# Tile 1's weighed x of the state-space layer laid out in the buffer of the projected rest

## The chip, the cores and the metric

The kernel runs on the 8 cores of one Trainium2 chip. Each core executes the same program on its own half of one of 4 sequences; the cores exchange nothing. The metric is the device time of the slowest core in microseconds. A core has five engines with queues of their own: TensorE (PE, matmuls), VectorE (DVE), ScalarE (ACT), GpSimd (POOL) and SyncE (SP, which here issues the DMAs). Each works through its queue in order and waits on semaphores for the others.

## What is computed

The reference is one layer of a hybrid network: a Mamba block, a feed-forward layer with 8 experts, a second state-space block (SSD, in chunks of 32 tokens), and the feed-forward layer again, each on the layer-normalised x and added to it. The change concerns the SSD block:

```python
x_raw = silu(x_raw)                                  # 64 heads of 8
xh = x_raw.reshape(b, Tt, N_HEADS, HEAD_DIM)
x_gamma = xh * lam[..., None]
x_beta = x_shift * ((1.0 - lam) * alpha)[..., None]
y = _ssd_chunked(x_gamma, A, B_mat, C_mat, dt) + _ssd_chunked(x_beta, A, B_shift, C_mat, dt)
y = y.reshape(b, Tt, D_INNER)
y = _rms_norm(y) * silu(z)
return y @ W_out
```

## The kernel before

**Tiles.** A core holds 512 tokens as 4 tiles of 128: two of the prefix (the sequence's first half, or zeros) and two of its own, for which alone an output is written. The loops over `m` in `phase_ssd_ffn` run over the two own tiles, which this document calls tile 0 and tile 1. Each tile has 4 chunks of 32 tokens (`c`), and the 512 inner columns are treated as 4 groups of 128 (`g` or `j`), 4 heads at a time (`i`).

**Order of the work.** The program is written by hand: each engine's queue is the order of the calls at the end of its block (`sequence(m)` for TensorE), and the semaphores are set by hand. Nothing schedules it anew.

**The rest.** In front of the block the layer's input is projected. The columns that are neither z nor x (B, C, dt, lambda and theta, 288 per token) go to a buffer `rest` of 4 x 288 float32 per partition. ScalarE and VectorE read it up to `norm_bc` (line 2374 and on); after that nothing does.

**The weighed x.** VectorE multiplies the x of a tile by a weight per head (`weigh_inside`, line 2412, two halves `b` for each tile) and lays the product out in `xgw[m]`. SyncE then spreads it over the diagonal blocks of `xbd`, which lies in the shared region (`spread_inner`, line 1862): 16 DMAs for each tile, each from 32 partitions of 512 bytes and each counting 16 on the semaphore `s_inner`. All 16 are issued one behind the other. Tile 0 is laid out in `y`, tile 1 in `y2`. Both are buffers that get their own contents only later: `y` the result of a tile before its norm, `y2` the squares of it.

**Who waits for the transfers.** TensorE needs `xbd` for the products inside a chunk (`earlier_tokens`, lines 2017 to 2028, matmuls at line 2024): it waits until `s_inner` has counted tile 0, or both tiles, before the first group of a tile. VectorE's `combine(0)`, which writes `y`, waits for tile 0's transfers (line 2496). ScalarE's `square(0)` (lines 2258 to 2263), which writes `y2`, waits at line 2261 for the transfers of both tiles.

**The stretch around the change.** While it works on tile 1, TensorE finishes tile 0. In `sequence(1)` at `j == 2` its queue holds, in this order: the decays of the last group (line 2001), four transposes of states (`turn_prev`, line 2060), the tail of tile 0 (line 2082, y times the output weights, and line 2085, the sum of squares as matmuls with a column of ones, which waits for `s_y2`), the own token of tile 1 (`own_token`, line 2014), and then `earlier_tokens(1, 0)` and `(1, 1)` (line 2024). Behind them stand the other transposes, `earlier_tokens(1, 2)` and `(1, 3)`, the transposes of the normalised rows for the feed-forward layer (line 454), and `earlier_chunks(1)` (line 2070), on which VectorE's `combine(1)` (line 2497) waits. VectorE takes the sum of squares of tile 0 further: it updates x, takes its statistics and normalises it (line 584). ScalarE's queue there is `decay(1, 2)` (line 2248), `square(0)` (line 2263), `take_prev(1, 0)` (line 2256), `decay(1, 3)`.

Of the kernel before, what the change touches and what calls it, by code (L numbers as in the profile page):

```python
# [45 lines left out]
def wait_if(eng, sem, count):  # L46

    if count > 0:
        eng.wait_ge(sem, count)
# [1546 lines left out]
def phase_ssd_ffn(nc, sems, x_res, ident, keep, weights, scale, const, primer, ffn, s_out, out):  # L1596
# [9 lines left out]
    DI = w["W_out"].shape[0]  # L1606
    HP = DI // H
# [3 lines left out]
    NC = P // Q  # L1611
    NQ = P // Q
    HG = H // NQ
    NG = DI // P
    NM = NT - TB
# [7 lines left out]
    with ExitStack() as ctx:  # L1623
        def sb(name, shape, dt=F32):
            return ctx.enter_context(nc.sbuf_tensor("s_" + name, shape, dt))
# [4 lines left out]
        def sem(name):  # L1630
            return sems.enter_context(nc.semaphore("s_" + name))
# [17 lines left out]
        rest = sb("rest", [P, NT, REST])  # L1649
# [40 lines left out]
        pT = zn[:].rearrange("p (i t) d -> p i (t d)", i=NC // 2)  # L1690
        y = sb("y", [P, NG, P])
        y2 = sb("y2", [P, NG, P])
        xgw = [home[:].rearrange("p g t -> p (g t)").rearrange("p (i g q b) -> p i g q b", i=NQ, q=HP, b=2) for home in (y, y2)]

        gT = bsq[:].rearrange("p a n -> p (a n)").rearrange("p (g t) -> p g t", g=NG)
        ms = sb("ms", [P, 1])
# [41 lines left out]
        s_inner = sem("x_spread_over_diagonal")  # L1738
# [441 lines left out]
        def _(act):  # L2180
# [76 lines left out]

            def square(m):
                act.wait_ge(s_y, m + 1)
                if m == 0:  # L2260
                    act.wait_ge(s_inner, 16 * NC * NQ * NM)
                wait_if(act, s_tail, m)
                nc.scalar.activation(y2[:], y[:], ACT.Square).then_inc(s_y2, 1)

# [24 lines left out]
            for m in range(NM):  # L2289
                for j in range(ST):  # L2290
                    decay(m, j)
                    if j == 2 and m > 0:
                        square(m - 1)
                    if (m, j) == (NM - 1, ST - 1):
                        primer.load(act, ACT.Silu)
                    if j >= 2:
                        take_prev(m, j - 2)
            ffn.take_zT(act, F0)
            square(NM - 1)
            ffn.silu(act, F0, 0)  # L2300
            ffn.tanh(act, F0)
# [276 lines left out]
def hybrid_block(nc, ins, keep_dram, out):  # L2578
    with ExitStack() as ctx:
        x_res = ctx.enter_context(nc.sbuf_tensor("x_res", [P, NT, D], F32))  # L2580
        ident = ctx.enter_context(nc.sbuf_tensor("ident", [P, P], F32))
        keep = ctx.enter_context(nc.sbuf_tensor("keep_factor", [P, 1], F32))
        s_out = ctx.enter_context(nc.semaphore("out_stored"))
        s_keep = ctx.enter_context(nc.semaphore("keep_loaded"))
        a = {n[len("L0_attn_a_"):]: v for n, v in ins.items() if n.startswith("L0_attn_a_")}
        s = {n[len("L0_attn_b_"):]: v for n, v in ins.items() if n.startswith("L0_attn_b_")}
        f = {n[len("L0_ffn_"):]: v for n, v in ins.items() if n.startswith("L0_ffn_")}
        bias = FfnBiases(nc, ctx, f)
        primer = Primer(nc, ctx)
        scale = Scales(nc, ctx)  # L2590
        weights = FfnWeights(nc, ctx, f)

        ffn = Ffn(nc, ctx, [[0, 1], [2, 3], [2], [3]], x_res, ident, bias, weights, scale,
                  n_few=2 * weights.E // weights.EB)
        with ExitStack() as before_ffn2:
            with ExitStack() as before_ssd:
                region = before_ffn2.enter_context(nc.sbuf_tensor("shared_region", [P, (NDA + NHS + NHC) * KD * TH], F32))
                ssd = SsdWeights(nc, before_ffn2, before_ssd, ctx, s)
                const = SsdConstants(nc, ctx, region, ssd, ident)
                split = WeightSplit(nc, before_ssd, ctx, weights, ssd, scale)  # L2600

                def load_later(sp):
                    weights.load(sp)
                    ssd.load(sp)

                phase_mamba_ffn(nc, ctx, x_res, ident, keep, keep_dram, s_keep, a, a["x"], load_later, bias, split,
                                ssd, region, const, primer, ffn)
            phase_ssd_ffn(nc, ctx, x_res, ident, keep, ssd, scale, const, primer, ffn, s_out, out)
# [33 lines left out]
```

## Time and profile before

| | us |
|---|---|
| median of 3 runs | 236.69 |
| the runs | 236.12, 236.69, 243.58 |
| the profiled execution | 236.91 |
| span of its slowest core (core 1) | 235.1 |
| spans of the other cores | 232.4 to 234.5 |

The span is the time from a core's first to its last instruction; the time of an execution is some 2 us more. In the profile, busy times are those of one core. PE's busy time stands at 84% of the span, VectorE's at 75%, ScalarE's at 49%, GpSimd's at 40%. Times within the trace are microseconds from the span's start. A row of the timeline has start, duration, engine, line, operation, output and inputs, and in square brackets the idle time before it with what ended it. The granted clock of TensorE is a share of 2.4 GHz: 1.00 is that level, 0.50 is 1.2 GHz, and what lies between is a mean over both.

### The profile page before, as it was taken

What the parts mean: (1) busy time and instruction counts of PE and PEld (TensorE: products, weight loads), DVE (VectorE), ACT (ScalarE), POOL (GpSimd) and SP (SyncE); (2) the same over time, 40 slices, a digit from 0 to 9 for tenths busy, and PEclk for the clock granted to TensorE, in tenths of its full rate; (3) what the DMA queues carried; (4) which work ended last, traced back from release to release, by engine and by line L of the source; (5) the groups of instructions that cost most, each with busy time, mean ns of one, the idle gap of its engine ahead of it and who ended that gap; (6) DMA issues with size and microseconds to landing.
All of it is one profiled execution on the core that took longest, in us unless ns stands there. A gap on an engine that the chain in (4) does not pass through costs nothing. (4 is left out here: it accounts for less than half of the span.)

```text
span 235.1 us, 3662 instructions; the slowest of 8 cores (232.4 to 235.1 us)
## 1 busy us (share of the span) xinstructions
PE 197.4 (84%) x1246; PEld 131.1 (56%) x1246; DVE 176.8 (75%) x409; ACT 115.5 (49%) x217; POOL 93.9 (40%) x138
## 2 busy tenths in 40 slices
PE   7998999774765897989899997799898995998981
PEld 7985776231221453433467465647687994964650
DVE  2256999999999979999888767559999392276442
ACT  8134899990597515632053442578722215224240
POOL 7137347754444445556185522211398000002111
PEclk9999999999557599999999999999999999799998
DMA  4899593420202100300000000000021120000000
GB/s 91 228 280 271 153 234 69 143 106 0 89 0 89 53 36 1 89 0 0 3 0 0 0 4 0 1 3 0 6 25 17 21 23 9 3 0 1 3 22 22
DMA packets 18861, 12.32 MB, mean 52 GB/s; under 512 B 11926, under 2 KB 17562, under 8 KB 18842
## 3 DMA queue, kind: packets, MB, share of 16 engines
q1 hardware_dynamic: 18842, 12.08, 19.1%
q8 instruction: 10, 0.16, 0.3%
q14 instruction: 9, 0.07, 0.1%
HBM read 11.25 MB, written 0.29 MB: 49 GB/s over the span
## 5 line engine op out<-in xcount | busy, mean ns | idle before, releaser
L936 POOL TENSOR_TENSOR shared_region<-shared_region,m_c_sb 128x512 f32<-128x512 f32 x31 | 39.3, 1267 | 19.0 <-DVE shared_region L1384 17.4
L1062 PE MATMUL m_yps<-shared_region,ident 128*128 128x512 f32 x64 | 38.7, 692 | 3.9 <-DVE m_g L1394 3.5
L1234 ACT ACTIVATE shared_region<-m_delta,m_a_neg 128x256 f32<-128x256 f32 x64 | 27.5, 497 | 9.4 <-DVE shared_region L1384 6.9
L1062 PEld LDWEIGHTS m_yps<-shared_region,ident 128*128 128x128 f32 x64 | 13.9, 222 | 8.8 <-issue 5.0
L676 DVE SCALAR_TENSOR_TENSOR f_acc<-f_s,f_gate,f_acc 128x256 f32<-128x256 f32 x30 | 15.0, 500 | 2.5 <-ACT f_s L545 1.5
L545 ACT ACTIVATE f_s<-m_front,scale_back 128x512 f32<-128x512 f32 x12 | 8.3, 688 | 17.0 <-PE m_front L496 17.0
L1384 DVE TENSOR_TENSOR_SCAN shared_region<-shared_region,m_carry,m_Bps 128x256 f32<-128x256 f32 x22 | 15.8, 740 | 0.9
L1052 PE MATMUL m_Bps<-m_bc,m_sel 96*128 96x512 bf16 x22 | 9.4, 437 | 7.7 <-DVE shared_region L1384 7.7
L1373 DVE TENSOR_TENSOR m_Bps<-m_u,m_Bps 128x512 f32<-128x512 f32 x22 | 14.9, 676 | 0.0
L1384 DVE TENSOR_TENSOR_SCAN shared_region<-shared_region,m_Bps 128x256 f32<-128x256 f32 x22 | 14.1, 673 | 0.8
L493 PE MATMUL m_front<-f_parts,f_zh 128*128 128x512 f16 x48 | 14.3, 379 | 0.0
L1823 POOL TENSOR_TENSOR s_rr<-s_ms,shared_region 128x1 f32<-128x1 f32 x2 | 1.1, 547 | 28.0 <-DVE s_ms L2508 28.0
L1052 PEld LDWEIGHTS m_Bps<-m_bc,m_sel 96*128 96x128 bf16 x22 | 2.2, 104 | 17.7 <-DVE shared_region L1384 16.7
L932 POOL COPY m_carry<-shared_region 128x2 f32<-128x2 f32 x16 | 3.0, 186 | 19.7 <-DVE shared_region L1384 19.7
L65 PE MATMUL m_turn_bank<-ident 128*128 128x128 f32 x44 | 8.4, 371 | 1.6 <-POOL ident L906 1.6
L2470 DVE TENSOR_TENSOR s_e<-s_e,s_cbm 128x512 f32<-128x512 f32 x8 | 6.8, 866 | 3.7 <-ACT s_e L2248 3.7
L2489 DVE SCALAR_TENSOR_TENSOR s_st<-s_st,s_ecs,s_sps 128x64 f32<-128x64 f32 x32 | 6.5, 272 | 4.1 <-PE s_sps L2040 4.0
L2248 ACT ACTIVATE s_e<-s_dps 128x512 f32<-128x512 f32 x8 | 4.7, 593 | 9.0 <-PE s_dps L2001 9.0
L2001 PE MATMUL s_dps<-shared_region,s_mst 128*128 128x128 f32 x64 | 9.0, 283 | 0.2 <-DVE s_mst L2423 0.2
L493 PE MATMUL m_front<-f_parts,f_zl 128*128 128x512 f16 x24 | 9.1, 379 | 0.0
L65 PEld LDWEIGHTS m_turn_bank<-ident 128*128 128x128 f32 x44 | 8.1, 283 | 1.7 <-POOL ident L906 1.6
L83 ACT ACT_TABLE_LOAD x7 | 9.0, 1283 | 0.1
(405 smaller groups left out, 507.0 us busy)
## 6 DMA issues: line engine op xcount, KB each, us to landing
m_c_sb<-m_c_rows SPq DMA_DIRECT2D x8, 512.0 KB, 3.9
split_whole<-in_L_ffn_expert_w SPq DMA_DIRECT2D x8, 256.0 KB, 6.8
s_w_in<-in_L_attn_b_W_in SPq DMA_DIRECT2D x2, 656.0 KB, 8.4
m_w_conv<-in_L_attn_a_conv_w SPq DMA_DIRECT2D x1, 1024.0 KB, 9.9
x_res<-in_L_attn_a_x SPq DMA_DIRECT2D x2, 256.0 KB, 6.6
m_w_in<-in_L_attn_a_in_proj_w SPq DMA_DIRECT2D x2, 256.0 KB, 5.4
s_w_out<-in_L_attn_b_W_out SPq DMA_DIRECT2D x1, 512.0 KB, 10.6
shared_region<-s_y SPq DMA_DIRECT2D x32, 16.0 KB, 1.9
```

Of the source, the lines that this page charges most:

```text
L65: nc.tensor.matmul(bank, ident[:], ident[:], start=True, stop=True)
L83: self.nc.scalar.activation(self.out[:, self.n:self.n + 1], self.one[:], func)
L493: nc.tensor.matmul(hps, z_part[:, q, k, :], self.weights.parts[:, j, w_part, k, :], start=(k == 0 and z_part is self.zh and w_part == 0), ...
L545: nc.scalar.activation(self.s[:, q, EB * j:EB * (j + 1), :].rearrange("p e n -> p (e n)"), self.h_bank(unit), ACT.Silu, scale=self.scale.b ...
L676: ins = nc.vector.scalar_tensor_tensor(acc, self.s[:, q, e, :], gate, acc, ALU.mult, ALU.add)
L936: nc.gpsimd.tensor_tensor(hc[:, step % NHC], hs[:, step % NHS], bc_mid(c_sb[:, quad % 2, n % NCQ, :], KD), ALU.mult).then_inc(s_hc, 1)
L1052: nc.tensor.matmul(bx[step % len(bx)], sel[:, n, :], bc_mid(bc3[:, h, :], KD), start=True, stop=True).then_inc(s_B, 1)
L1062: nc.tensor.matmul(yps[:].rearrange("p k t -> p (k t)"), ident[:], hc[:, step % NHC].rearrange("p k t -> p (k t)"), start=(n == 0), stop=( ...
L1234: ins = nc.scalar.activation(dA[:, step % NDA, m, :], delta[:, h, m, :], ACT.Exp, scale=a_neg[:, m, n:n + 1])
L1373: nc.vector.tensor_tensor(bank, u[:, h], bank, ALU.mult).then_inc(s_bx, 1)
L1384: ins = nc.vector.tensor_tensor_scan(hs[:, step % NHS, m, :], dA[:, step % NDA, m, :], bx[step % len(bx)][:, m, :], carry[:, n, m:m + 1] i ...
L2001: mm = nc.tensor.matmul(dps[:, j % 2, i, :], mst[:, m, hg * NQ:(hg + 1) * NQ, :].rearrange("p h s -> p (h s)"), tri_c[:].rearrange("p c t ...
```

## The change

The buffer of tile 1's weighed x is now the first 512 float32 of `rest`; tile 0's stays `y`. Since `y2` is no longer read by the transfers, `square(0)` doesn't wait for them. No instruction is added, taken away or put elsewhere in a queue; the 16 transfers of tile 1 read from the other buffer.

```diff
-        xgw = [home[:].rearrange("p g t -> p (g t)").rearrange("p (i g q b) -> p i g q b", i=NQ, q=HP, b=2) for home in (y, y2)]
+        xgw = [home[:, 0:DI].rearrange("p (i g q b) -> p i g q b", i=NQ, q=HP, b=2)
+               for home in (y[:].rearrange("p g t -> p (g t)"), rest[:].rearrange("p t r -> p (t r)"))]
...
             def square(m):
                 act.wait_ge(s_y, m + 1)
-                if m == 0:
-                    act.wait_ge(s_inner, 16 * NC * NQ * NM)
                 wait_if(act, s_tail, m)
                 nc.scalar.activation(y2[:], y[:], ACT.Square).then_inc(s_y2, 1)
```

## Rows read from the trace of the kernel before

**Rows 1.** Table of cores: span and mean granted clock.
```profile
core 1: 235.1 us, clock 0.945
...
core 5: 233.2 us, clock 0.949
...
core 7: 232.4 us, clock 0.963
```

**Rows 2.** Chain that ended last, core 1: start us, us, what.
```profile
194.42 1.87 DMA shared_region<-s_y
...
196.38 0.64 ACT s_y L2263
```

**Rows 3.** Timeline of core 1, 181 to 207 us.
```profile
181.97 13.05 SPq L1862 DMA_DIRECT2D shared_region<-s_y  x16
...
189.87 0.69 DVE L2501 TENSOR_TENSOR s_y<-s_yps,s_y 128x512 f32<-128x512 f32 x1
...
190.60 0.60 ACT L2248 ACTIVATE s_e<-s_dps 128x512 f32<-128x512 f32 x1 [3.93 <-PE s_dps L2001]
...
196.38 0.63 ACT L2263 ACTIVATE s_y<-s_y 128x512 f32<-128x512 f32 x1 [5.18 <-DMA shared_region<-s_y]
...
197.06 1.05 PE L2085 MATMUL s_mps<-shared_region,s_y 128*128 128x1 f32 x8 [2.58 <-ACT s_y L2263]
...
197.97 1.21 PE L2014 MATMUL s_yps<-ident,s_xdl 128*128 128x128 f32 x8
...
199.11 2.32 PE L2024 MATMUL s_yps<-s_e,shared_region 128*32 128x32 f32 x64
...
206.10 0.69 DVE L2497 TENSOR_TENSOR s_y<-s_ops,s_ecs 128x512 f32<-128x512 f32 x1 [0.62 <-PE s_ops L2070]
```

**Rows 4.** Timeline of core 5, 196 to 205 us.
```profile
196.49 1.05 PE L2085 MATMUL s_mps<-shared_region,s_y 128*128 128x1 f32 x8 [1.61 <-ACT s_y L2263]
197.40 1.14 PE L2014 MATMUL s_yps<-ident,s_xdl 128*128 128x128 f32 x8
198.47 1.54 PE L2024 MATMUL s_yps<-s_e,shared_region 128*32 128x32 f32 x64
...
200.88 0.41 DVE L584 TENSOR_SCALAR f_z<-x_res,f_mv,f_rstd 128x256 f32<-128x256 f32 x1 [0.66 <-POOL f_rstd L425]
...
202.00 0.44 PE L454 MATMUL s_fps<-ident,f_z 128*128 128x128 f32 x2
...
204.20 0.69 DVE L2497 TENSOR_TENSOR s_y<-s_ops,s_ecs 128x512 f32<-128x512 f32 x1 [0.62 <-PE s_ops L2070]
```

**Rows 5.** Timelines of core 4 (first row) and core 7, TensorE at line 2085.
```profile
194.46 1.05 PE L2085 MATMUL s_mps<-shared_region,s_y 128*128 128x1 f32 x8 [1.48 <-ACT s_y L2263]
...
195.56 1.05 PE L2085 MATMUL s_mps<-shared_region,s_y 128*128 128x1 f32 x8 [0.92 <-ACT s_y L2263]
```

**Rows 6.** Stretches of cores 1, 1, 4, 5: busy by engine, then PEclk, DMA, GB/s.
```profile
198.00:200.00 2.00, 2.00 (x37) 1.81 (x37) 1.29 (x4) 1.48 (x2) 0.55 (x1) 0.73 0.00 0
200.00:202.00 2.00, 2.00 (x48) 1.94 (x45) 1.12 (x5) 0.00 (x0) 0.55 (x1) 0.50 0.00 0
...
196.00:198.00 2.00, 2.00 (x51) 1.78 (x50) 1.26 (x6) 0.89 (x2) 0.55 (x1) 0.57 0.00 0
...
198.00:200.00 2.00, 2.00 (x70) 1.84 (x70) 1.26 (x6) 0.91 (x2) 0.55 (x1) 1.00 0.00 0
```

**Rows 7.** Line 1862 on core 1: SyncE's ns for one issue, us to landing.
```profile
L1862 SPq DMA_DIRECT2D shared_region<-s_y x32: 586/595/2197, 167.9 to 194.4; - x32
...
DMA to landing us min/median/max: 1.9/1.9/3.7
```

**Rows 8.** Line 2412 on core 1: ns min/median/max, then both halves of tile 1.
```profile
L2412 DVE TENSOR_TENSOR s_y<-s_xg,s_gw x4: 415/423/1293, 167.1 to 181.5; 128x256 f32<-128x256 f32 x4
...
173.68 1.29 DVE L2412 TENSOR_TENSOR s_y<-s_xg,s_gw 128x256 f32<-128x256 f32 x1
...
181.53 0.41 DVE L2412 TENSOR_TENSOR s_y<-s_xg,s_gw 128x256 f32<-128x256 f32 x1
```

## The prediction

> **What bounds the kernel now.** I read first the table of cores, since the time is that of the slowest. Core 1 ends last with a span of 235.1 us; core 5 has 233.2 and core 7 has 232.4 [rows 1]. The cores exchange nothing, so each can be reckoned alone and the last one counts. The profiled execution took 236.91 us, 1.8 us more than core 1's span; the sum below is made against that execution. It lies 0.2 us above the median of the runs, 236.69, so I take the same difference off at the end.
>
> Then I read the chain of work that ended last, between 194 and 207 us on core 1 [rows 2]. The reader is to see a DMA that lands at 194.42 + 1.87 = 196.29 us, and right behind it a Square of ScalarE at 196.38. The matmuls of line 2085, which need the squares, follow at 197.06 [rows 3]. So the last of tile 1's 16 transfers, by way of the very wait that the change deletes, is on the path that sets the end.
>
> The timeline of core 1 shows how that comes [rows 3]. SyncE begins tile 1's 16 transfers at 181.97 and is busy with them for 13.05 us. VectorE had finished y of tile 0 at 189.87 + 0.69 = 190.56, so the Square's data had been there for 5.7 us. ScalarE was free at 190.60 + 0.60 = 191.20 and sat idle for 5.18 us; the row names the DMA. TensorE had come to the end of line 2082 and then stood still for 2.58 us, waiting for the Square.
>
> **The change part by part.** Nothing is added and no instruction changes its place. The Square of tile 0 loses one wait, and tile 1's weighed x is written by VectorE into another buffer, from which SyncE's 16 transfers then read.
>
> *The Square.* It can run at 191.20 and end at 191.83, by its own 0.63 us [rows 3]. TensorE leaves line 2082 at 197.06 − 2.58 = 194.48, so the squares are there 2.6 us before they are asked for, and line 2085 follows without a gap. The two steps behind the Square on ScalarE (a PSUM copy at line 2256 and the next Exp at line 2248) can only come earlier.
>
> *What is late next.* After line 2085 TensorE does line 2014, and then line 2024, which has its own wait for the same 16 transfers. So the wait does not vanish, it moves two steps down the queue, and it costs something only if TensorE gets there before the transfers. Core 1: line 2085 takes 197.97 − 197.06 = 0.91 us to the start of the next [rows 3], line 2014 takes 198.47 − 197.40 = 1.07 us on core 5 at full clock [rows 4]. TensorE arrives at 194.48 + 0.91 + 1.07 = 196.46; the last transfer has landed at 196.29. The two meet with 0.17 us to spare. Line 2024 then starts at 196.46 and no longer at 199.11: 2.65 us won.
>
> *The clock.* From line 2024 to VectorE's line 2497, core 1 needs 206.10 − 199.11 = 6.99 us [rows 3], core 5 only 204.20 − 198.47 = 5.73 us for the same work [rows 4]. The stretches tell why: core 1's granted clock is 0.73 and then 0.50 (the lower level, 1.2 GHz) between 198 and 202 us, core 5's is 1.00 (2.4 GHz) from 198 to 200 [rows 6]. The fall comes behind the idle stretch of line 2085 and costs 6.99 − 5.73 = 1.26 us. Not every core has it: core 4 fell to 0.57 after 1.48 us of idleness [rows 5, 6], core 5 kept its clock after 1.61 us [rows 4, 6]. With the idle stretch gone I take it that the fall goes too.
>
> The Trainium skill says why two like stretches end differently (TensorE: Matmul & The Clock Gate, Part 1: The HAM clock gate): the monitor that sets the clock looks at activity in a free-running way that does not start with the kernel. The rows of cores 4 and 5 agree with that. By this rule a wait shorter than before still may meet a fall, which is the second rival below.
>
> *Sums.* Core 1: line 2497 moves from 206.10 to 196.46 + 5.73 = 202.19, that is 3.91 us, so it ends at 235.1 − 3.9 = 231.2. Core 5 has no fall to lose; it wins its 1.61 us of idleness [rows 4] and ends at 233.2 − 1.6 = 231.6. Core 7 had the least to win, 0.92 us [rows 5], and ends at 232.4 − 0.9 = 231.5. The slowest is then core 5 at 231.6, so the kernel wins 235.1 − 231.6 = 3.5 us. What bounds it is TensorE's own queue, from line 2082 on.
>
> *Whether the rest follows.* From line 2497 to the end it is 235.1 − 206.10 = 29.0 us on core 1 and 233.2 − 204.20 = 29.0 us on core 5 [rows 1, 3, 4]: a chain without slack that takes over any shift in full. One thing could be late inside the shifted part: the normalised rows (line 584) that the next transposes (line 454) need. On core 5 they are ready at 200.88 + 0.41 = 201.29 and asked for at 202.00 [rows 4]. Both hang on the end of line 2085, so these 0.7 us of slack stay.
>
> *The other buffer.* VectorE's four writes (line 2412) take from 415 to 1293 ns, the median is 423 [rows 8]. The long one is the first half of tile 1; the second half went to the same buffer in 0.41 us [rows 8], so the buffer is not the cause and I cost the move at nothing. Its bounds are the two ends of that row: 0.9 us won if the long one becomes a short one, 0.9 us lost if the short one becomes long, as both stand in VectorE's line before the transfers. For a transfer the nearest rows are its own: SyncE is busy 586 to 2197 ns with one, median 595, and it lands after 1.9 to 3.7 us [rows 7]. The pieces stay 32 partitions of the same 512 bytes, so I take the median and nothing for the change.
>
> **Rivals.**
> - *The clock falls all the same.* Line 2085 is short work and a small wait may be left. For it: the cores differ at like idleness [rows 4 to 6]. Against it: the idle stretch is gone on all cores but for a rest on core 1. Price 1.26 us on the last core: 231.6 + 1.3 = 232.9, a gain of 2.2 us, 234.5 us.
> - *The moved wait takes over.* Line 2024 still waits for the transfers, and core 1 has only 0.17 us to spare. One more issue as long as the longest, 2.20 for 0.60 us [rows 7], lands 1.6 us later; TensorE would then wait 1.4 us, and with a fall of 1.26 us core 1 would end at 231.2 + 2.7 = 233.9, a gain of 1.2 us: 235.5 us. In its mild form, without the fall, 234.2 us. For it: the transfers are on the chain today. Against it: core 1 already carries the longest issue here.
> - *Slower: reading from the other buffer makes each transfer longer.* Place: SyncE's 16 issues. Core 1 is where it was when line 2024 starts at 199.11 again, 2.8 us after today's landing, so from 2.8 / 16 = 0.18 us more for each issue (0.60 to 0.78) it decides. Two per cent slower (4.7 us) needs 0.47 us each, 1.07 us an issue: 241.4 us. For it: single issues do take 2.2 us. Against it: the median of 32 issues is 0.60 us, and the shape stays.
> - *Faster by over 2%.* That needs 4.7 us, so core 5 down at 230.4. The long write of VectorE becoming short gives 0.9 us more for every core, 4.4 in all, 232.3 us; it would take something else besides. Against it: TensorE's queue has no idleness left to give here.
> - *The change does nothing*, since line 2024 waits for the same count. Against it: the work between the two waits, 0.91 + 1.07 us and the Square's 0.63, stands behind the landing today and before it then.
>
> **How the numbers follow.** My forecast has 0.74: 236.69 − 3.5 = 233.2 us, 1.5% faster. The clock that falls all the same has 0.11, the moved wait that takes over or leaves no gain 0.06, slower transfers 0.03, faster by over 2% 0.06. About 2% is what a measurement of this kernel can tell from no change, and forecast, clock and moved wait all lie within it: 0.91. The range goes down to the case with the short write, 232.2, and up to between the two rivals that eat the gain, 235.2.
>
> **What would show it.** Right: ScalarE's Square of tile 0 starts near 191.2 us and names VectorE, not a DMA; TensorE's idle stretch before line 2085 is gone, and line 2024 starts at about 196.5 us on core 1's clock, with less than 0.3 us of idleness before it; the granted clock stays 1.00 from 190 to 206 us on all cores; line 2497 to the end stays 29 us. Wrong: an idle stretch of a microsecond before line 2024 that ends with a DMA, a clock at 0.5 to 0.7 behind it, an issue median above 0.65 us from the other buffer, or a wait of TensorE at line 454.

## The result, and the profile after

The changed kernel takes 232.89 us (median of 4 runs, 232.64 to 233.00), the kernel before 236.41 us beside it. The ratio is 0.984 with a 95% interval of 0.981 to 0.988, 1.6% faster; it leaves out a slow run of the kernel before, 243.58 us. The medians differ by 3.5 us. The profiled execution took 232.97 us.

The table of cores, after (span and mean granted clock). The last core is now core 3, at 231.2 us; cores 1 and 5 of [rows 1] end at 230.3 and 230.7.

```profile
core 1: 230.3 us, clock 0.960
...
core 3: 231.2 us, clock 0.953
...
core 5: 230.7 us, clock 0.952
```

The timeline of core 3, after. It answers to [rows 3]; lines from 1694 to 2259 of the kernel before have moved on by one here, later ones back by one.

```profile
182.20 12.58 SPq L1863 DMA_DIRECT2D shared_region<-s_rest  x16
...
190.82 0.60 ACT L2249 ACTIVATE s_e<-s_dps 128x512 f32<-128x512 f32 x1 [3.93 <-PE s_dps L2002]
191.32 0.62 ACT L2262 ACTIVATE s_y<-s_y 128x512 f32<-128x512 f32 x1
...
192.82 1.89 PE L2083 MATMUL s_mps<-s_w_out,s_bsq 128*128 128x256 f32 x8
194.55 0.95 PE L2086 MATMUL s_mps<-shared_region,s_y 128*128 128x1 f32 x8
195.36 1.14 PE L2015 MATMUL s_yps<-ident,s_xdl 128*128 128x128 f32 x8
196.42 1.54 PE L2025 MATMUL s_yps<-s_e,shared_region 128*32 128x32 f32 x64
...
198.37 0.41 DVE L584 TENSOR_SCALAR f_z<-x_res,f_mv,f_rstd 128x256 f32<-128x256 f32 x1 [0.66 <-POOL f_rstd L425]
...
199.95 0.44 PE L454 MATMUL s_fps<-ident,f_z 128*128 128x128 f32 x2
...
202.16 0.69 DVE L2496 TENSOR_TENSOR s_y<-s_ops,s_ecs 128x512 f32<-128x512 f32 x1 [0.62 <-PE s_ops L2071]
```

The reader is to see that no bracket stands behind the Square (line 2262), line 2086 or line 2025: nobody waits there any more. The Square starts at 191.32, right behind the Exp of line 2249, while the transfers are still under way. TensorE goes through lines 2083, 2086, 2015 and 2025 without a gap. From line 2496 to the end it is 231.2 − 202.16 = 29.0 us, as before.

The chain that ended last, core 3 after. It answers to [rows 2]: between 179.76 us (line 2061) and 202.16 us (line 2496) it runs through TensorE alone, and no transfer is on it.

```profile
195.50 1.00 PE s_yps L2015 x8
196.49 1.47 PE s_yps L2025 x64
```

The stretches of core 3, after (busy by engine, then the granted clock, the DMA share and GB/s). The clock is 1.00, where core 1 had 0.73 and 0.50 [rows 6]; the same holds for all eight cores from 188 to 226 us.

```profile
198.00:200.00 2.00, 2.00 (x69) 1.79 (x69) 0.41 (x1) 0.60 (x1) 0.33 (x1) 1.00 0.03 8
200.00:202.00 2.00, 2.00 (x20) 2.00 (x19) 0.42 (x1) 0.66 (x2) 0.00 (x0) 1.00 0.00 0
```

The line of the transfers on core 3, after (ns of one issue, min/median/max, first and last start). The two buffers read alike, in answer to [rows 7]: median 597 and 596 ns, and with 1.9 us to land the last transfer is there at 194.2 + 1.9 = 196.1, some 0.3 us ahead of TensorE at line 2025. Reckoned the same way, the room over the eight cores is 0.2 us (core 0) to 1.2 us (core 4).

```profile
L1863 SPq DMA_DIRECT2D shared_region<-s_y x16: 585/597/1013, 168.1 to 178.3; - x16
L1863 SPq DMA_DIRECT2D shared_region<-s_rest x16: 585/596/1827, 182.2 to 194.2; - x16
...
DMA to landing us min/median/max: 1.9/1.9/3.4
```

### The profile page after: what moved, and what is told of

The parts are those of the page before. It is cut to its first block and busy times, and to the rows that moved or that the text cites. A ratio compares the mean times of both kernels' runs of the same rounds, so it can differ in the third digit from the quotient of the medians.

```text
span 231.2 us, 3661 instructions; the slowest of 8 cores (229.0 to 231.2 us)
## 1 busy us (share of the span) xinstructions
PE 194.9 (84%) x1246; PEld 128.8 (56%) x1246; DVE 176.9 (77%) x409; ACT 115.5 (50%) x217; POOL 94.1 (41%) x138
## 5 line engine op out<-in xcount | busy, mean ns | idle before, releaser
L444 POOL TENSOR_TENSOR f_ms<-f_ss,f_rms_eps 128x1 f32<-128x1 f32 x6 | 1.5, 255 | 18.0 <-ACT f_sq L563 18.0
L2002 PEld LDWEIGHTS s_dps<-shared_region,s_mst 128*128 128x128 f32 x64 | 8.0, 191 | 0.9 <-DVE s_mst L2422 0.6
L493 PEld LDWEIGHTS m_front<-f_parts,f_zh 128*128 128x128 f16 x48 | 4.7, 97 | 6.8 <-issue 2.9
```

The source lines that it names most:

```text
L493: nc.tensor.matmul(hps, z_part[:, q, k, :], self.weights.parts[:, j, w_part, k, :], start=(k == 0 and z_part is self.zh and w_part == 0), ...
L2002: mm = nc.tensor.matmul(dps[:, j % 2, i, :], mst[:, m, hg * NQ:(hg + 1) * NQ, :].rearrange("p h s -> p (h s)"), tri_c[:].rearrange("p c t ...
```

## The experiments

Ten kernels ran, in three groups; the kernels of a group and the kernel before share a chip. In each, cores are compared by what the profile shows of them, and times by the ratio to the kernel before.

**The two halves of the change.** First the buffer alone: `rest` is the home of tile 1's weighed x, and the Square waits as before.

```diff
                 act.wait_ge(s_y, m + 1)
+                if m == 0:
+                    act.wait_ge(s_inner, 16 * NC * NQ * NM)
                 wait_if(act, s_tail, m)
```

> One half of the change: tile 1's weighed x lies in the buffer of the rest, but the Square of tile 0 still waits for all 32 transfers. Theory (the whole gain comes from the deleted wait): no gain, ratio 1.000 within 0.004; TensorE stands still for 0.9 to 2.7 us before the sum of squares on each core, ScalarE's Square waits 3.5 to 5.3 us and names a DMA, and some cores show a granted clock near 0.5 for about 3 us behind it. Rival (the other buffer itself makes VectorE's write or the transfers quicker): a part of the 3.5 us comes here too, 0.4 us or more, with a median issue below 0.595 us or the long write of 1.29 us gone.

Measured: 1.0017 (0.998 to 1.005). The timeline of core 1 shows the idleness of [rows 3] again, and the line of the transfers has the same median. Three of the eight cores show a fall of the clock in this stretch, between 196 and 204 us. The idle stretches were 0.35 to 1.87 us, at their lower end shorter than expected. The buffer alone gives nothing.

```profile
195.92 0.63 ACT L2264 ACTIVATE s_y<-s_y 128x512 f32<-128x512 f32 x1 [3.57 <-DMA shared_region<-s_rest]
...
196.60 1.05 PE L2086 MATMUL s_mps<-shared_region,s_y 128*128 128x1 f32 x8 [0.96 <-ACT s_y L2264]
...
L1863 SPq DMA_DIRECT2D shared_region<-s_rest x16: 586/595/1069, 183.1 to 194.0; - x16
```

Then the wait alone: the transfers read from `y2` as before, and the Square writes into `rest`, where line 2086 then reads the squares.

```diff
+        squares = rest[:].rearrange("p t r -> p (t r)")[:, 0:DI].rearrange("p (g t) -> p g t", g=NG)
...
-                if m == 0:
-                    act.wait_ge(s_inner, 16 * NC * NQ * NM)
                 wait_if(act, s_tail, m)
-                nc.scalar.activation(y2[:], y[:], ACT.Square).then_inc(s_y2, 1)
+                nc.scalar.activation(squares, y[:], ACT.Square).then_inc(s_y2, 1)
```

> The other half of the change: tile 1's weighed x stays in y2 and its transfers read from there as before; instead the Square writes into the buffer of the rest, and so need not wait. Theory (the deleted wait is all): the whole gain, ratio to the kernel before 0.982 to 0.988, no idleness before the sum of squares, the clock at 1.00 from 190 to 206 us on all cores. Rival (the gain needs the transfers to read from another buffer): ratio 1.000, or a part of the gain.

Measured: 0.986 (0.980 to 0.991), the whole gain. No core's clock falls from 184 to 224 us. (Core 5's fell at 168 to 172 us, ahead of this stretch, as one core's did with the buffer alone, with five matmuls and with GpSimd's operand moved; the tallies of falls here leave these out.) The timeline of core 2 shows the same unbroken run of TensorE; from the start of line 2083 to its end, 230.9 us, it is 38.5 us, and 231.2 − 192.82 = 38.4 us on core 3 of the changed kernel.

```profile
192.44 1.89 PE L2083 MATMUL s_mps<-s_w_out,s_bsq 128*128 128x256 f32 x8
194.17 0.95 PE L2086 MATMUL s_mps<-shared_region,s_rest 128*128 128x1 f32 x8
194.98 1.14 PE L2015 MATMUL s_yps<-ident,s_xdl 128*128 128x128 f32 x8
196.05 1.55 PE L2025 MATMUL s_yps<-s_e,shared_region 128*32 128x32 f32 x64
```

**The clock.** The kernel before with five matmuls that nobody reads, where TensorE stands still; they write a bank that is free by then.

```diff
+                if m == 0:
+                    pe.wait_ge(s_e, ST + 3)
+                    keep_busy(nc, decay_banks[0][:, 0:P], ident, 5)
                 pe.wait_ge(s_y2, m + 1)
```

> The kernel before, with five matmuls that nobody reads put into TensorE's queue between the two halves of tile 0's tail, where it stands still. The wait of the Square stays as it was. Theory (3.5 us on the slowest core are some 2.3 us of idleness and 1.26 us of a clock that falls behind it): the landing of the transfers still sets when the sum of squares begins, so the idleness is only painted over; the clock stays at 1.00 from 190 to 206 us on all cores, the slowest core loses its fall alone and ends 0.8 to 1.4 us earlier, ratio 0.994 to 0.997. Rival A (the clock is all): ratio near 0.985. Rival B (the fall has another cause than this idleness): the clock still falls on some cores and the ratio is 1.000.

Measured: 1.0011 (0.998 to 1.004). This expectation failed. Timeline and stretches of core 1 show why: five matmuls took 1.28 us and left 1.75 us of idleness, and the clock fell all the same in this stretch, on four cores of eight.

```profile
194.03 1.28 PE L65 MATMUL s_dps<-ident 128*128 128x128 f32 x10
...
197.05 1.05 PE L2088 MATMUL s_mps<-shared_region,s_y 128*128 128x1 f32 x8 [1.75 <-ACT s_y L2266]
...
198.00:200.00 2.00, 2.00 (x16) 1.78 (x18) 1.30 (x4) 1.48 (x2) 0.55 (x1) 0.57 0.00 0
200.00:202.00 2.00, 2.00 (x64) 1.96 (x62) 1.12 (x5) 0.00 (x0) 0.55 (x1) 0.58 0.00 0
```

So it was left open whether the fall comes from the idleness or from something else there. The same with ten matmuls told the two apart:

```diff
-                    keep_busy(nc, decay_banks[0][:, 0:P], ident, 5)
+                    keep_busy(nc, decay_banks[0][:, 0:P], ident, 10)
```

> As the kernel with five idle matmuls in the wait, but ten, 2.56 us by the 1.28 us that five took: longer than the idleness before the sum of squares on most cores (0.9 to 2.6 us). Theory (the clock falls because TensorE stands still there, and five matmuls left 1.2 to 1.75 us of it on the cores that fell): no core's clock falls between 190 and 206 us; all cores carry 2.6 us of filling instead, so from line 2082 to the end it takes 41.0 us where the changed kernel takes 38.4, and the slowest core ends 1.0 to 1.6 us before the kernel before, ratio 0.993 to 0.996. Rival (the fall comes from what TensorE does there, not from its idleness): falls stay on three or four cores and the ratio is 1.000 to 1.006.

Measured: no fall on any of the eight cores between 184 and 228 us, and core 4, the last one at 233.4 us, needs 233.4 − 192.48 = 40.9 us from line 2082 to the end, where 41.0 was expected. The ratio is 0.998 (0.994 to 1.002): its interval holds the expected gain, and no gain as well. That the fall hangs on the idleness is shown by the clock, in one profiled execution; that its price is a third of the gain rests on the traces, not on this ratio. Another run of this kernel had a core end at 236.1 us; it left no trace, so why stays open. Timeline and stretch of core 4:

```profile
192.48 1.89 PE L2082 MATMUL s_mps<-s_w_out,s_bsq 128*128 128x256 f32 x8
194.21 2.39 PE L65 MATMUL s_dps<-ident 128*128 128x128 f32 x20
196.67 1.05 PE L2088 MATMUL s_mps<-shared_region,s_y 128*128 128x1 f32 x8
...
198.00:200.00 2.00, 2.00 (x71) 1.88 (x69) 1.30 (x4) 1.09 (x2) 0.55 (x1) 1.00 0.00 0
```

**The wait that moved.** The changed kernel with `MORE` of tile 1's transfers cut in two, 4 and then 1.

```diff
                     for i in range(NQ):
-                        sp.dma_start(xbd[i * Q:(i + 1) * Q, m, c, :, i].rearrange("p g q b -> p g (q b)"),
-                                     xgw[m][c * Q:(c + 1) * Q, i].rearrange("p g q b -> p g (q b)")).then_inc(s_inner, 16)
+                        pieces = 2 if m == 1 and NQ * c + i < MORE else 1
+                        for n in range(pieces):
+                            lo, hi = n * Q // pieces, (n + 1) * Q // pieces
+                            sp.dma_start(xbd[i * Q + lo:i * Q + hi, m, c, :, i].rearrange("p g q b -> p g (q b)"),
+                                         xgw[m][c * Q + lo:c * Q + hi, i].rearrange("p g q b -> p g (q b)")).then_inc(s_inner, 16)
...
-                    pe.wait_ge(s_inner, 16 * NC * NQ * (m + 1))
+                    pe.wait_ge(s_inner, 16 * (NC * NQ * (m + 1) + MORE * m))
```

> The changed kernel, with the first four of tile 1's 16 transfers cut into two of half the partitions each: 20 issues for the same bytes. Theory (the wait has moved to line 2025, the products inside a chunk, and the transfers land only 0.2 to 0.5 us before TensorE comes there): four issues at 0.64 us land 2.5 us later, TensorE stands still there for 2.0 to 2.4 us, the kernel loses as much, and 1.26 us more where the clock falls on the last core: 235.0 to 236.4 us, 0.995 to 1.000 of the kernel before. Rival (the transfers have room now that the Square does not wait): 232.9 us, ratio 0.985.

Measured: 0.998 (0.994 to 1.001), the gain is gone. TensorE waits at the products (here line 2029) on all eight cores, 1.04 to 1.91 us, less than the 2.0 to 2.4 expected, and four cores' clock falls behind it. Core 3, the last one, in its timeline and stretches:

```profile
197.26 2.09 PE L2029 MATMUL s_yps<-s_e,shared_region 128*32 128x32 f32 x64 [1.86 <-DMA shared_region<-s_rest]
...
198.00:200.00 2.00, 2.00 (x47) 1.94 (x42) 0.00 (x0) 0.00 (x0) 0.00 (x0) 0.50 0.00 0
200.00:202.00 2.00, 2.00 (x66) 1.67 (x64) 0.00 (x0) 0.60 (x1) 0.00 (x0) 0.72 0.03 8
```

> The changed kernel, with one of tile 1's 16 transfers cut in two, 17 issues. Theory (the room before line 2025 is 0.2 to 0.5 us): one issue of 0.64 us uses it up; TensorE stands still 0.1 to 0.5 us before line 2025 on most cores, named after the DMA, the clock stays, and the time is 233.0 to 233.4 us. Rival (more room than that): no core waits there.

Measured, in one run: 232.96 us. Only two cores waited, core 0 for 0.50 us and core 4 for 1.36 us, and not most of them, so the expected idleness failed. These two also had the longest single issues, 1.91 and 2.67 us; core 4's 17 issues took 14.32 us and core 1's 12.05. One issue more is within what the issues differ from core to core, so the room is not one number: it is a few tenths of a microsecond on one core and over 0.6 us on another. Core 4's clock did not fall, though it stood still for 1.36 us.

```profile
196.52 1.54 PE L2029 MATMUL s_yps<-s_e,shared_region 128*32 128x32 f32 x64 [1.36 <-DMA shared_region<-s_rest]
```

**Landing earlier instead.** The kernel before, waits and buffers as they were, with tile 1's second half weighed right behind its first.

```diff
             weigh_inside(1, 0)
+            weigh_inside(1, 1)
             mask_cb()
...
-                    if (m, j) == (0, 1):
-                        weigh_inside(1, 1)
```

> The kernel before with both waits and with y2 as the home, but VectorE weighs the second half of tile 1 right behind the first, so SyncE can start tile 1's transfers as soon as tile 0's have landed, near 179.6 us and not at 182. Theory (only the time at which the last transfer lands matters): it lands some 2.4 us earlier, near 193.9 us, the Square ends near 194.6, when TensorE asks for it, the idleness before the sum of squares shrinks to 0 to 0.4 us, and the time comes near that of the changed kernel, 232.9 to 233.6 us (ratio 0.985 to 0.989). Rival (the buffer or the wait as such costs, whatever the landing): 236.4 us, ratio 1.000.

Measured: 1.011 (1.004 to 1.018), slower, so the expected time failed. The transfers did land early enough: in the timeline of core 2 the Square runs without waiting, TensorE goes from line 2082 to 2085 without a gap, and from there it takes 238.0 − 199.71 = 38.3 us to the end, just as in the changed kernel. But all of it begins later: from the first of VectorE's two writes to line 2082 it takes 199.71 − 175.58 = 24.1 us, on core 1 of the kernel before 192.59 − 173.68 = 18.9. The writes are 3.4 of these 5.2 us: they took 5.14 us where they used to take 1.29 and 0.41, and ended together with GpSimd's large product. TensorE meanwhile stood still for 5.02 us, and behind that the clock fell, on all eight cores between 176 and 186 us; on core 2 that is 1.4 us more, since lines 2040 to 2060 take 186.73 − 183.22 = 3.51 us where core 1 before took 179.53 − 177.45 = 2.08.

```profile
175.58 5.14 DVE L2412 TENSOR_TENSOR s_y<-s_xg,s_gw 128x256 f32<-128x256 f32 x2
...
176.56 3.89 POOL L1818 TENSOR_TENSOR s_mst<-s_dA,shared_region 128x2048 f32<-128x2048 f32 x1
...
183.22 2.08 PE L2040 MATMUL s_sps<-s_bm,s_xw 128*128 128x256 f32 x4 [5.02 <-DVE s_st L2489]
...
198.21 0.62 ACT L2263 ACTIVATE s_y<-s_y 128x512 f32<-128x512 f32 x1
...
199.71 1.89 PE L2082 MATMUL s_mps<-s_w_out,s_bsq 128*128 128x256 f32 x8
```

**Two tries at a faster version.** Both take up that contention. In the first the changed kernel weighs both halves of tile 1 late, behind GpSimd's products.

```diff
-            weigh_inside(1, 0)
             mask_cb()
...
                     if (m, j) == (0, 1):
+                        weigh_inside(1, 0)
                         weigh_inside(1, 1)
```

> The changed kernel, with the first half of tile 1 weighed where the second is, behind the second mask of tile 0 and no longer in front of the mask of C times B. Theory (VectorE's long write of 1.29 us is long because GpSimd works on 128x512 and 128x2048 float32 at the same time; it took 3.9 us for the second half when that was moved there): both halves take 0.41 us, VectorE's queue reaches the states 1.3 us earlier and loses 0.4 us again later, TensorE starts its unbroken stretch 0.4 to 0.9 us earlier, and the time is 232.0 to 232.5 us, ratio to the kernel before 0.980 to 0.983. Rival (GpSimd's work then slows VectorE's next instructions by as much, or TensorE was not ready for an earlier start): 232.9 us, ratio 0.984 to 0.986. Where the later first half delays tile 1's transfers past TensorE's arrival at line 2025, idleness shows there and the time rises above 232.9.

Measured: 0.989 (0.984 to 0.994), no faster than the changed kernel, so the expected time failed. Both writes are short (0.75 us together), but little is won by it. In the timeline of core 2 VectorE now stands still for TensorE twice where the long write used to stand: the write had covered that. Counted from VectorE's last product before that place (line 2422), TensorE's unbroken stretch (line 2061) begins 179.63 − 172.82 = 6.81 us later, on core 3 of the changed kernel 179.76 − 172.77 = 6.99: 0.2 us sooner, where 0.4 to 0.9 was expected.

```profile
172.82 1.21 DVE L2422 TENSOR_TENSOR s_mst<-s_dA,shared_region 128x1024 f32<-128x1024 f32 x1
...
174.80 0.42 DVE L2462 COPY s_st<-s_mps 128x256 f32<-128x256 f32 x1 [0.31 <-PE s_mps L1971]
175.83 1.62 DVE L2488 SCALAR_TENSOR_TENSOR s_st<-s_st,s_ecs,s_sps 128x64 f32<-128x64 f32 x8 [0.60 <-PE s_sps L2041]
...
179.63 0.66 PE L2061 MATMUL s_fps<-ident,s_st 128*128 128x128 f32 x4
```

The same in the timeline of core 3 of the changed kernel, with the mask that comes next in VectorE's queue:

```profile
172.77 1.21 DVE L2422 TENSOR_TENSOR s_mst<-s_dA,shared_region 128x1024 f32<-128x1024 f32 x1
...
177.55 1.77 DVE L2469 TENSOR_TENSOR s_e<-s_e,s_cbm 128x512 f32<-128x512 f32 x1
...
179.76 0.66 PE L2061 MATMUL s_fps<-ident,s_st 128*128 128x128 f32 x4
```

In the second GpSimd's operand of tile 1's decays stands behind its other products and waits until VectorE has weighed tile 1.

```diff
-            last_decay_operand()
             prepare_outer(1)
+            pool.wait_ge(s_g, NM + 1)
+            last_decay_operand()
```

> The changed kernel, with GpSimd's decay operand of tile 1 (128x2048 float32, 3.9 us) put behind its products for tile 1 and made to wait until VectorE has weighed tile 1. Theory (GpSimd's and VectorE's element-wise work hold each other up when they run at the same time): VectorE's first mask of tile 0 takes 0.7 us and not 1.77, its second 0.7 and not 1.06, TensorE's unbroken stretch begins some 1.0 to 1.5 us earlier; against that the operand comes about 0.8 us after TensorE wants it for tile 1's first decays. Sum 0.2 to 0.7 us faster than the changed kernel: ratio to the kernel before 0.981 to 0.984, beside the changed kernel on the same chip 0.997 to 0.999. Rival (VectorE's long instructions have another cause than GpSimd): the mask still takes 1.7 us, TensorE waits for the operand, and the time rises 1 to 2 us above the changed kernel's.

Measured: 1.013 (1.008 to 1.017), slower, so this expectation failed too. In the timeline of core 4 VectorE's first mask takes 0.68 us as expected. But TensorE's stretch (here line 2062) begins 179.23 − 172.46 = 6.77 us behind VectorE's product, only 0.2 us sooner than in the changed kernel. And the operand, now 4.69 us long, keeps TensorE waiting for 3.72 us where 0.8 was expected, with the clock down behind it on all eight cores.

```profile
172.46 1.21 DVE L2423 TENSOR_TENSOR s_mst<-s_dA,shared_region 128x1024 f32<-128x1024 f32 x1
...
177.23 0.68 DVE L2470 TENSOR_TENSOR s_e<-s_e,s_cbm 128x512 f32<-128x512 f32 x1
...
179.23 0.60 PE L2062 MATMUL s_fps<-ident,s_st 128*128 128x128 f32 x4
...
181.18 4.69 POOL L1819 TENSOR_TENSOR s_mst<-s_dA,shared_region 128x2048 f32<-128x2048 f32 x1 [4.32 <-DVE s_rest L2412]
185.92 2.08 PE L2003 MATMUL s_dps<-shared_region,s_mst 128*128 128x128 f32 x8 [3.72 <-POOL s_mst L1819]
```

Beside it the changed kernel itself ran once more.

> The changed kernel itself, beside the one with GpSimd's operand moved, on the same chip. Ratio to the kernel before 0.982 to 0.988, as measured; no fall of the clock between 190 and 206 us on any core and no idleness of TensorE before line 2086.

Measured: the changed kernel again gave 0.988 (0.983 to 0.993). No clock fell from 190 to 206 us, and no core waited at line 2086. But core 6 waited for the transfers at line 2025, 0.54 us: one of its issues took 2.57 us. The last core, core 5, ended at 232.8 us; it came to line 2083 at 194.41 us, later than any core of the first changed profile (192.82 at most), and from there took 38.4 us. What made that core the last lies ahead of line 2083. Core 6, in its timeline and in the line of the transfers:

```profile
195.78 1.54 PE L2025 MATMUL s_yps<-s_e,shared_region 128*32 128x32 f32 x64 [0.54 <-DMA shared_region<-s_rest]
...
L1863 SPq DMA_DIRECT2D shared_region<-s_rest x16: 586/611/2565, 181.0 to 193.8; - x16
```

## Why the prediction was right

**The time.** 233.2 us was forecast and 232.89 measured, a gain of 3.5 us by both. Its main step, that the last transfer sets the end only by way of the Square's wait, is shown by the two halves: the deleted wait gives 0.986 by itself, the other buffer 1.002. That the number comes within 0.3 us is in part luck: the changed kernel again gave 0.988, and its last core reached line 2083 1.6 us later than the last core here (194.41 against 192.82 us).

**The moved wait.** That line 2025 would not take over came out, and so did how narrow that is: 0.3 us were left on the last core (0.17 forecast), and four issues more take the whole gain back. In the second profile of the changed kernel one core of eight did wait there, 0.54 us, and was not the last. The second rival was thus real and only just did not decide.

**A term that was mis-sized.** From line 2082's start to line 2024's it was to take 196.46 − 192.59 = 3.87 us on core 1 (192.59 is line 2082's start in its timeline), and it took 196.42 − 192.82 = 3.60 us on core 3 after. 0.16 of the 0.27 us are the end of line 2082: its row gives 1.89 us, but the next matmuls start 1.73 us behind it, so the idle stretches of [rows 3, 4, 5] were each 0.16 us longer than they read. The other 0.10 us are line 2085, 0.91 us to the next start behind a wait and 0.81 us without one. Each core won that little more, where the transfers allowed it. The forecast room on core 1 falls with this term: it would have come to line 2024 at 192.59 + 3.60 = 196.19 us, 0.1 us ahead of the landing at 196.29. That no core waited in the changed profile is therefore in part luck too: the longest issue of its last core was 1.83 us, where core 1 had had one of 2.20. The row of core 1 before:

```profile
192.59 1.89 PE L2082 MATMUL s_mps<-s_w_out,s_bsq 128*128 128x256 f32 x8
```

**The clock.** The fall of 1.26 us on the last core went, as forecast: from line 2025 to line 2496 core 3 took 202.16 − 196.42 = 5.74 us, where 5.73 was forecast. By this kernel's profiles the fall hangs on the idleness: in the kernel before and the kernels with the buffer alone, five matmuls or four issues more, 15 of 32 cores fell in this stretch; in the changed kernel (twice), the wait alone, ten matmuls and both halves late, where TensorE is kept busy there but for the one wait of 0.54 us, none of 40. Each of these profiles is of one execution. How long a core stood still does not tell whether it falls: 0.96 us was enough on core 1 of the kernel with the buffer alone, 1.36 us was not on core 4 with one issue more. That fits the free-running monitor that the Trainium skill describes (TensorE: Matmul & The Clock Gate, Part 1); no run here shows the monitor itself.

**What was said of core 5.** It was to be the last at 231.6; the last was core 3 at 231.2. Which core comes last depends on when each reaches line 2083 (190.60 to 192.82 us in the changed profile), and that differs from run to run.

**The slack at line 454.** It was to stay 0.7 us and grew to 199.95 − 198.78 = 1.17 us. VectorE's mask of the last group no longer stands in front of tile 0's norm, since the Exp behind the Square comes earlier too. It is off the path and gave no time.

**The write into the other buffer.** Costed at nothing, and so it was: 0.41 and 1.29 us as in [rows 8]. Why the first half is long was not asked; the kernels with the early half and with both halves late show that it is GpSimd beside it. The 0.9 us that the prediction gave for a short write, and with it the lower end of the range, was too much: with both halves late TensorE's stretch began 0.2 us sooner.

## What to carry to other kernels

A buffer lent to a transfer until its own contents come makes its next writer wait for that transfer, and the price is not the wait alone: here a third of the last core's gain was TensorE's clock, which fell behind 2.6 us of idleness. When such a wait goes, look for the next waiter on the same semaphore and reckon when it gets there, for the new room may be a few tenths of a microsecond. And where an instruction looks long, see first what stands behind it: cutting VectorE's 1.29 us write to 0.4 us brought TensorE 0.2 us and no time that could be measured, since it had covered a wait for TensorE.

## What was not expected of the hardware

VectorE's products of two tensors in SBUF and GpSimd's hold each other up for whole instructions. A mask that takes 0.68 us alone took 1.77 us beside GpSimd's 128x2048 product, and a write of 0.41 us ended 0.27 us after that 3.89 us product did; in the other direction the product grew from 3.89 to 4.69 us beside VectorE's masks. The state updates between them, which read one operand from PSUM, took 1.62 us for eight beside that product and without it. The Trainium skill states just this (SBUF — State Buffer, SBUF: two separate sides): one pair of ports is locked for a whole instruction between GpSimd and a VectorE operation with two inputs in SBUF. The traces agree with it.

SyncE's issues are not even: most take 0.6 us, but single ones up to 2.7 us, so that the 16 of tile 1 took 11.7 to 13.5 us over the cores of the changed kernel's two profiles. What makes an issue long was not tried and stays open.
